# Steps of four or five groups of tiles in the gather passes of a graph network

## The edit

The tiles and the ring stay. A step now has a number of groups of its own: 6 in the first, then eleven times 4, 4, 4, 5, then 4, 4, 4, 3; that makes 49 steps for the same 208 groups. A `turn` is a full round of the ring, of which there are still 52, and all counters of tiles, groups and gathers go by it. The parts of a block are spread over the tiles of the step that it has. The setup takes the lowest target of each step in eight reductions in place of one. Thirteen small stores put zeros into the spare rows of four tables in device memory.

```diff
-STEPS = -(-TILES // RING)
+TURNS = -(-TILES // RING)
+PERIOD = (4, 4, 4, 5)
+PERIODS = 11
+STEP_GROUPS = (6,) + PERIOD * PERIODS + (4, 4, 4, 3)
+STEPS = len(STEP_GROUPS)
+FIRST_GROUP = [sum(STEP_GROUPS[:i]) for i in range(STEPS + 1)]
+assert FIRST_GROUP[STEPS] == TURNS * GROUPS
...
-                        own(nc.vector.tensor_reduce(minr, basef[:, 0:STEPS * GROUPS].rearrange("o (s g) -> o s g", g=GROUPS),
-                                                    AX.X, ALU.min))
+                        span_of = FIRST_GROUP[1 + len(PERIOD)] - FIRST_GROUP[1]
+                        steps_of = slice(1, 1 + len(PERIOD) * PERIODS)
+                        for r in range(len(PERIOD)):
+                            some = basef[:, FIRST_GROUP[1]:FIRST_GROUP[steps_of.stop]].rearrange("o (a g) -> o a g", g=span_of)
+                            at = FIRST_GROUP[1 + r] - FIRST_GROUP[1]
+                            own(nc.vector.tensor_reduce(minr[:, steps_of].rearrange("o (a r) -> o a r", r=len(PERIOD))[:, :, r],
+                                                        some[:, :, at:at + PERIOD[r]], AX.X, ALU.min))
+                        for i in (0, *range(steps_of.stop, STEPS)):
+                            own(nc.vector.tensor_reduce(minr[:, i:i + 1], basef[:, FIRST_GROUP[i]:FIRST_GROUP[i + 1]], AX.X, ALU.min))
...
-                        def step(i, works, per_tile=per_tile):
+                        def step(i, works):
 
                             due = [[w, 0] for w in works]
-                            for k in range(RING):
-                                per_tile(i, k)
+                            first, n = FIRST_GROUP[i] * GROUP, STEP_GROUPS[i] * GROUP
+                            for j in range(n):
+                                turn, k = divmod(first + j, RING)
+                                (per_tile_last if per_tile_last and turn == TURNS - 1 else per_tile)(turn, k)
                                 for one in due:
-                                    while one[1] <= k:
+                                    while one[1] < (j + 1) * RING // n:
                                         one[1] = next(one[0], RING)
...
-                                             work.part(eng, i - 1, when_due(lambda: block_at(i)), i * GROUPS + BANKS_FREE)]
+                                             work.part(eng, i - 1, when_due(lambda: block_at(i)), FIRST_GROUP[i] + BANKS_FREE)]
...
-                        for i in turns(pool, 0, STEPS):
+                        for i in turns(pool, 0, TURNS):
...
+                        spare = []
+                        for table, width in ((rows256[1], H), (rows_yh, YH)):
+                            spare += [table[SPARE:NPAD, c:c + P] for c in range(0, width, P)]
+                        for dst in spare:
+                            sp.dma_start(dst, zeros[:, :]).then_inc(stored, 16)
+                        spare16 = []
+                        for table, width in ((parts256[1], PARTS * H), (parts_yb, PARTS * D)):
+                            spare16 += [table[SPARE:NPAD, c:c + P] for c in range(0, width, P)]
+                        for dst in spare16:
+                            sp.dma_start(dst, zeros[:, 0:P // 2].bitcast(B16)).then_inc(stored, 16)
```

More of the change, by code:

```diff
@@ L554, in over @@
                             if work.LATE:
-                                step(1, [work.part(eng, 0, when_due(lambda: block_at(1)), GROUPS + BANKS_FREE)])
+                                step(1, [work.part(eng, 0, when_due(lambda: block_at(1)), FIRST_GROUP[1] + BANKS_FREE)])
                                 for i in turns(eng, 2, STEPS):
                                     works = [work.late_part(eng, i - 2, block_at(i - 1) if eng is nc.sync else None, routed=True),
-                                             work.part(eng, i - 1, when_due(lambda: block_at(i)), i * GROUPS + BANKS_FREE)]
+                                             work.part(eng, i - 1, when_due(lambda: block_at(i)), FIRST_GROUP[i] + BANKS_FREE)]
                                     step(i, works[::-1] if eng is nc.sync else works)
@@ L562, in over @@
                             else:
-                                def full_step(i, per_tile):
+                                for i in turns(eng, 1, STEPS):
                                     b = None if eng is nc.tensor else when_due(lambda: block_at(i))
[L565 to L570, removed]
+                                    step(i, [work.part(eng, i - 1, b, FIRST_GROUP[i] + BANKS_FREE)])
                             work.leave(eng, STEPS - 1)
@@ L656, in _ @@
                             for k in range(2):
-                                act.wait_ge(sem[f"rel_loaded{k}"], STEPS * 16 + 16)
-                                act.wait_ge(sem[f"ywin_loaded{k}"], STEPS * 16 + 16)
+                                act.wait_ge(sem[f"rel_loaded{k}"], TURNS * 16 + 16)
+                                act.wait_ge(sem[f"ywin_loaded{k}"], TURNS * 16 + 16)
                     @block.sync
@@ L1797, in _ @@
                         own(nc.vector.tensor_copy(far_f[:, 0:1], more[0:1, 0:1]))
-                        own(nc.vector.memset(far_f[:, 1:2], float(STEPS * GROUPS - 1)))
+                        own(nc.vector.memset(far_f[:, 1:2], float(TURNS * GROUPS - 1)))
                         own(nc.vector.tensor_scalar(far_f[:, 0:2], far_f[:, 0:2], bad[:, :], 1.0, ALU.mult, ALU.add))
@@ L2013, in steps @@
                         def steps(eng):
-                            return eng.value_load(far[0:1, 1:2], min_val=1, max_val=STEPS * GROUPS)
+                            return eng.value_load(far[0:1, 1:2], min_val=1, max_val=TURNS * GROUPS)
                         @block.scalar
@@ L2367, in _ @@
                                      embp[:, :, :, :].rearrange("p m c d -> p m (c d)")).then_inc(stored, 16)
-                        sp.wait_ge(stored, 16)
+                        sp.wait_ge(stored, 16 * (1 + len(spare) + len(spare16)))
                     @block.vector
```

## The computation

```python
for l in range(L):                                   # L = 3
    agg = jax.ops.segment_sum(h[src], dst, num_segments=N) / deg
    logits = jnp.concatenate([h, agg], axis=-1) @ router_W[l] + router_b[l]
    vals, idx = jax.lax.top_k(logits, TOPK)
    gates = jax.nn.softmax(vals, axis=-1)
    gate_dense = jnp.zeros_like(logits).at[rows, idx].set(gates)
    weak = jax.nn.relu(jnp.einsum('nh,ehf->nef', agg, weak_W[l]) + weak_b[l])
    sh = jax.nn.relu(jnp.einsum('nh,ehf->nef', agg, strong_W1[l]) + strong_b1[l])
    strong = jnp.einsum('nef,efh->neh', sh, strong_W2[l]) + strong_b2[l]
    experts = jnp.concatenate([weak, strong], axis=1)
    moe = jnp.einsum('ne,neh->nh', gate_dense, experts)
    conf = jax.nn.sigmoid(h @ conf_W[l] + conf_b[l])
    h = h + conf * moe
# the layer after it, L2, on the same edges
theta = x[dst] - x[src]
w = jax.nn.sigmoid(jax.nn.relu(theta @ W1 + b1) @ W2 + b2)
agg = jax.ops.segment_sum(w * theta, dst, num_segments=n_nodes)
return agg + indeg * (x @ W4 + b4)
```

## Where the time went without the edit

| | before |
|---|---|
| median of 3 runs | 8120.74 us (8120.35 to 8125.07) |
| the profiled execution: its time, and its span in the trace | 8123.66 us, 8121.7 us |
| TensorE matmuls, busy | 7188.8 us, 89% of the span |
| VectorE, ScalarE, GpSimd, busy | 47%, 27%, 40% |
| granted TensorE clock, mean | 0.878 |

### Its profile

The page is one execution under the profiler, slowest core; times in us unless marked ns, Lnnn a source line. Parts: engine busy times, 40 slices in busy tenths (PEclk is TensorE's granted clock), DMA queues, the critical chain, the costliest instruction groups (busy, mean ns, idle before and its releaser), DMA issues. The chain is left out here.

```text
span 8121.7 us, 157203 instructions
## 1 busy us (share of the span) xinstructions
PE 7188.8 (89%) x53551; PEld 5137.8 (63%) x53551; DVE 3843.6 (47%) x10828; ACT 2190.8 (27%) x6625; POOL 3264.9 (40%) x3380
## 2 busy tenths in 40 slices
PE   0788876999997999999899999978888887989899
PEld 0455545888886888887677777745555554545455
DVE  5999963444443444443344444456666661212111
ACT  1444431222222222222333334312222220000000
POOL 0000005666664666665555555446656650000000
PEclk6999987999998999999899999955555558999999
DMA  3333325555554555554544444434444446646565
GB/s 103 102 120 118 119 96 154 154 155 155 154 155 137 154 154 154 155 154 125 158 141 138 143 139 139 126 98 124 124 123 124 125 110 209 195 165 195 177 195 160
DMA packets 694798, 1162.43 MB, mean 143 GB/s; under 512 B 251145, under 2 KB 495149, under 8 KB 691955
## 3 DMA queue, kind: packets, MB, share of 16 engines
q0 software_dynamic: 200640, 601.97, 26.8%
q1 hardware_dynamic: 446578, 420.78, 17.1%
q10 hardware_dynamic: 46784, 129.65, 4.5%
HBM read 960.67 MB, written 191.47 MB: 142 GB/s over the span
## 5 line engine op out<-in xcount | busy, mean ns | idle before, releaser
L598 POOL DMA_INDIRECT ring<-parts,idx x2496 | 2402.9, 963 | 1601.6 <-issue 715.8
L1182 PE MATMUL y<-big,strong 128*128 128x256 f32 x4992 | 1244.3, 392 | 0.0
L1221 PEld LDWEIGHTS hid<-agg,big 128*128 128x128 f32 x9984 | 1187.6, 192 | 64.7 <-issue 50.8
L2197 PE MATMUL agg_ps<-sheet,big 128*128 128x448 f16 x6174 | 1194.4, 354 | 36.3 <-DMA sheet<-adj 36.3
L1221 PE MATMUL hid<-agg,big 128*128 128x128 f32 x9984 | 1198.6, 275 | 0.0
L598 POOL DMA_INDIRECT ring<-rows_yh,idx x832 | 810.6, 974 | 607.8 <-PE sums L742 319.9
L1114 ACT ACTIVATE strong<-hid,s_b 128x128 f32<-128x128 f32 x2496 | 710.6, 367 | 1237.0 <-PE hid L1221 1237.0
L1182 PEld LDWEIGHTS y<-big,strong 128*128 128x128 f32 x4992 | 897.4, 190 | 171.2
L2197 PEld LDWEIGHTS agg_ps<-sheet,big 128*128 128x128 bf16 x6174 | 605.1, 99 | 584.1 <-DMA sheet<-adj 38.5
L723 DVE TENSOR_TENSOR acc<-acc,sums 128x128 f32 (+1 forms) x832 | 222.4, 267 | 1319.5 <-PE sums L742 1313.2
L2007 POOL MEMSET acc<- 128x6400 f32 x4 | 21.7, 5431 | 1968.9 <-POOLq L79 1006.4
(11 more groups left out here) (372 smaller groups left out, 8417.7 us busy)
## 6 DMA issues: line engine op xcount, KB each, us to landing
sheet<-adj SPq DMA_DIRECT2D x294, 784.0 KB, 4.2
ring<-parts,idx POOLq DMA_INDIRECT x2496, 3.2
adj<-big ACTq DMA_DIRECT2D x7, 5488.0 KB
adj<-acc ACTq DMA_DIRECT2D x7, 5488.0 KB
relb<-rel_rows ACTq DMA_DIRECT2D x106, 256.0 KB, 4.1
parts<-cut SPq DMA_DIRECT2D x105, 192.0 KB, 1.8
h<-rows SPq DMA_DIRECT2D x156, 128.0 KB
rows<-row SPq DMA_DIRECT2D x105, 128.0 KB, 1.7
```

The source lines that it names most:

```text
L598: nc.gpsimd.indirect_dma_start(ring[:, k, :], None, table, bass.IndirectOffsetOnAxis(ap=idx[:, h, c:c + 1].bitcast(U32), axis=0),).then_in ...
L1182: ins = nc.tensor.matmul(y, s["strong"][:, e % 2, k, :], w["s2"][:, k, e, :], start=False, stop=(k == 3))
L1221: ins = nc.tensor.matmul(p["hid"][:, bank_at, j * P:(j + 1) * P], w["s1"][:, k, e, j * P:(j + 1) * P], s["agg"][:, k, :], start=(k == 0), ...
L2197: last = nc.tensor.matmul(ps[:, g % 2, 0:HALF_COLS], now[:, b, c, :], sheet[:, k, s * HALF_COLS:(s + 1) * HALF_COLS], start=(b == 0 and c ...
```

## Measured

Run time went down by 2.3%.

The kernel became faster: 7929.96 us (7920.96 to 7941.03, 8 runs) against 8121.12 us (8112.3 to 8125.07, 8 runs), a ratio of 0.9766 with a 95% interval of 0.9755 to 0.9777. The profiled execution after has a span of 7932.7 us, 189.0 us less than the one before.

The account below looks back on a forecast made before the run. TensorE was taken to set the time in the three expert gather passes. 8121 us less 200 (193 there, 7 in the fourth pass) plus 25 (20 first steps, 5 setup) gives about 7946 us, range 7910 to 7990.

Parts of the forecast that it names:

- TensorE sets the time of the first two passes, a block costs 20.7 us, and a longer first step gives back up to 10 us a pass: First two passes: TensorE never pauses, saving 2 x 3 x 20.7 us; longer first step costs up to 10 us each.
- The third pass gains in the same way, 23 us a block, 69 us less up to 10: Third gather pass: about 23 us of a 26.7 us step are the block; three fewer save 3 x 23 us.
- The fourth pass gains only its blocks' TensorE time, 7 us: Fourth pass, without expert work: small products on TensorE save about 2.3 us a block, 7 us in all.
- Spare stores and setup cost 5 us: Setup: the spare stores and the extra reductions may cost 5 us.
- It ends slower if the schedule slips and blocks run behind the pass: Steps of four groups often too early for their block: schedule slips by two or more, near 8180 us; slower 0.03.

## Review

### Why the prediction was right in its sum, and where it was wrong

The main cause is the work that is left out: three of 52 blocks in each of the three expert passes, 288 of 4992 records of the expert product. With the uneven steps kept and all 52 blocks put back, the kernel took 8158.15 us against 8123.38 us before the change; with 49 blocks in steps of another shape it took 7955.22 us. The time came out at 7929.96 us, forecast 7946 us, within the range of 7910 to 7990. Two of the terms were wrong by some 30 us each, with opposite signs; that they nearly cancel, so that the sum came so close, is luck.

- *TensorE sets the time of the first two passes, a block costs 20.7 us, and a longer first step gives back up to 10 us a pass.* Right. A step of four takes 24.04 us after as before and a fifth group 0.8 us more, so a block costs 20.8 us; three are 62.4 us, and the passes became 59.2 and 55.5 us shorter. The longer first step is part of the rest: in the second pass the first block starts 40.0 us behind the start of the pass, before 36.3 us, and the step of that block takes 27.5 us, before 23.3.
- *The third pass gains in the same way, 23 us a block, 69 us less up to 10.* This step failed: it gained 34.0 us. I took the cost of a step to be what TensorE computes in it, and did not ask where the parts of a block move in a step of 20 tiles. There, the part of VectorE at place 12 of 16 comes behind the addition of the fourth group; the stores, the loads of the next block and its `agg` follow it, TensorE waits up to 3.8 us, and the granted clock fell from 1.00 to 0.57 in the 8 us around the end of such a wait. With the parts put back to the places of a step of four, the pass took 1339.1 us in place of 1381.6, at a mean clock of 1.00 in its middle, and the kernel 7907.63 us. The pass was then 76.6 us shorter than before the change, so the price of a block was not what failed.
- *The fourth pass gains only its blocks' TensorE time, 7 us.* This step failed too: it gained 41.0 us. Of TensorE's time I counted the busy part alone: that fell by 6.9 us in the pass, as forecast, but its idle time fell by 34 us, from 172.4 to 138.3. A step of four takes 25.8 us there; a group without block work takes 5.07 us in the trace after, so a block costs 25.8 - 4 x 5.07 = 5.5 us, over half of it waits of TensorE (2.6 us for the weighted one-hots of VectorE, 0.5 us for ScalarE), and three are 16.5 us. Another 18.5 us are in the eleven steps of five: with a block's parts spread over five groups such a step takes some 29 us, with the parts over the first four groups 30.6 to 31.1, and the whole pass 1334.1 us in place of 1315.6. With all 52 blocks put back in uneven steps the pass still took 1329.8 us, 26.8 less than before the change. The spread of the parts hides their waits; some 6 us beyond these two terms I have not split.
- *Spare stores and setup cost 5 us.* Too much: the first pass starts 0.9 us later.
- *It ends slower if the schedule slips and blocks run behind the pass.* It did not happen: 4704 records are 147 blocks of 32, 49 for each expert pass (48 in its steps, one behind it), and none is left for the spare block.

The same spread of a block's parts thus helps one pass and hurts another. In both, what a step costs is set by the place of a wait in the fixed order of the engines, beside the busy time.

### What to carry to other kernels

Where a pipeline has a fixed number of slots, count the slots that do nothing: if the engine that sets the time is full in them, each is worth its whole busy time, and this can be read before a line is written. When slots change their length, look at the order of every engine at the new places: one part that moves behind a wait for another engine delays all that hangs on it, here through two stores and two loads to the first matmul of the next block. And price a stage that is not full by its step time less its bare steps, not by the busy time of what goes.

### What the runs showed of the hardware

A short wait can cost about twice its length in a stretch that is otherwise full. In the third pass after the change, around the end of a wait of 3.78 us, the granted clock was 0.57 over 8 us, that is, mostly the lower of its two levels, 1.2 GHz, and four matmuls of 512 columns took 3.78 us in place of 1.98. Over the whole pass, with the parts put back to their old places, TensorE had 19.6 us less idle time (91.0 us in place of 110.6) and also 22.9 us less busy time (1248.3 in place of 1271.2), for the same 11184 matmuls.

Not every wait had this price. In the changed kernel the first matmul of a block waits 2.3 to 3.8 us behind each of the eleven steps of five, and the clock fell during or just behind eight of these waits. In the middle of the pass it also fell behind one wait of 1.45 us. With the parts at their old places it fell twice there, behind waits of 1.44 and 1.46 us, and stayed at 1.00 behind one of 2.08 us. So the length of a wait alone does not tell whether the clock falls.

Of the Trainium skill, the page "TensorE: Matmul & The Clock Gate", section "HAM oscillation — how this bites in real kernels", tells of waits that come back in every round of a loop, so that TensorE starts each round at the low clock. This trace agrees in part: a round is four steps here, and the clock fell in eight of eleven.

The fourth pass stayed at a clock of 0.50, before the change as after it, although TensorE was busy in 177.3 and 180.8 of 200 us there (5400 to 5600 us). In the changed kernel its waits are short, at most 1.8 us from 5250 to 6450 us, but there are up to three in each step.
